# One transformer layer on one core: partial-array products made whole, and the FFN's products moved ahead in TensorE's order

## The chip, the cores and the metric

One NeuronCore of a Trainium2 chip runs the whole program. The metric is the device time of one execution in microseconds; lower is better. The engines are TensorE (PE, with its weight loads as PEld), VectorE (DVE), ScalarE (ACT), GpSimd (POOL) and SyncE (SP), each with its own instruction order.

## The reference

The input is 8 sequences of 1024 tokens of width 256. Two blocks follow one another, each with a residual and a layer norm without weights. The attention is over the heads of one token (16 by 16 logits for each token), and the FFN is applied to the half of the tokens that score highest.

```python
q = rope(x @ Wq + bq);  k, v = split((x @ Wdown + bdown) @ Wup + bup)   # 16 heads of 16
att = softmax(einsum('bthd,btgd->bthg', q, k) / 4)      # across heads, token by token
x = layernorm(x + einsum('bthg,btgd->bthd', att, v) @ Wout + bout)
scores = x @ w_router                                   # top 512 of 1024 per sequence
h = gelu(x[top] @ W1 + b1)                              # 256 -> 1024
x = layernorm(x.at[top].add(sigmoid(top_scores) * (h @ W2 + b2)))
```

Both q and k of a token are turned by the same rotation, which leaves their product unchanged, and the kernel doesn't apply it.

## The kernel before

The 8192 tokens are cut into 64 tiles of 128 tokens, 8 tiles to a sequence (a batch, b). The program is one software pipeline over i: in iteration i each engine works on several tiles at different stages, tile i at the first stage, tile i - 1 at the next one, and so on. `tile(i, lag)` gives tile i - lag. Each engine runs its own copy of the loop, in an order that is written out by hand, and semaphores tie the engines together.

- TensorE, iteration i: `project(i)` (down-projection to 64 columns into psKV, L293; a bias product of 3 rows, L287, in `bias_rows`, and the query projection, L309, into psQ); `attention_out(i-4)` (bias, two transposes of the residual L325, output projection L329 into psW); the transpose of the score column of tile i-5 (L361); `project_values(i)` (L316); the counting for the rank of tile i-6 (L376); hidden units that are due (L387); row blocks that are due (bias, then L398); `sum_values(i-3)` (32 passes of transposing, L338, in two halves of 16); the turning of the chosen rows (8 transposes, L409).
- VectorE, iteration i: the sum over each head's products (the reduce, L704) and the maximum (L707) of tile i-2; for tile i-3 the reciprocal, the probabilities and the two products with the values (L724); `plus_sb` from a row block (L734); the variance of tile i-4 (L741); a share of GpSimd's product; the comparisons of tile i-5 (L775, L777).
- ScalarE, iteration i: copies of `oT_sb` (i-4, L429), `latT_sb` and `q_sb` (i); `row_sb` (i-4, L449); the score row (i-5, L457); `kv_sb` (i, L463); the square with its sum (i-4, L469); `out_sb` (i-5, L476); squares and scaling of finished FFN rows; 16 exponentials, one a head (i-2, L493); gelus that are due (L528); for the chosen rows of a batch the scaling (L534), the exponential for the gate (L538) and the copies to `chosenT` (L543).
- GpSimd, iteration i: the power and the score of tile i-5 (L564, L567), the route, two scatters of rows to DRAM (L586), the scaling factor of finished rows, the product of queries and keys of tile i-1 (L613), and the writing of finished rows to the output (L621).
- SyncE loads input tiles, stores finished tiles and loads the chosen rows.

When the FFN's pieces of batch b are due stands in `plan(b)`, counted from r = 8b + 13: before the change, load at r+4, turn (with the scaling of the chosen rows) at r+5, two hidden units in each of r+6 to r+9, a row block in each of r+10 to r+13; the last two batches have their own times. A step is named here by (i - 13) mod 8, so the hidden pairs stand in steps 6, 7, 0 and 1 and the row blocks in steps 2 to 5.

PSUM is used without a second buffer in two places that matter: `project(T)` waits until `kv_sb` of the tile before is copied, and `attention_out(T)` until `row_sb` of the tile before is.

Of the kernel before, what the change touches and what calls it, by code (L numbers as in the profile page):

```python
# [16 lines left out]
def build_layer(nc, xT, Wq, Wdown, bdown, Wup, Wout, biases, w_router, W1, b1, W2, out,  # L17
# [28 lines left out]
    def plan(b):  # L46
# [3 lines left out]
        usual = {"route": r + 1, "scatter": slots(tiles, r + 1, 2), "load": r + 4, "turn": r + 5,  # L50
# [6 lines left out]
        if b == B - 2:  # L57

            usual["scatter"] = slots(tiles, r + 1, 3)
            usual["load"], usual["turn"] = r + 3, r + 4  # L60
# [35 lines left out]
    with ExitStack() as ctx:  # L96
# [10 lines left out]
        wdown_sb = sb("wdown_sb", [P, KD, L])  # L107
# [16 lines left out]
        bias_parts = sb("bias_parts", [3, NB], BF16)  # L124
        ones_parts = sb("ones_parts", [3, P], BF16)
# [119 lines left out]
        def _(sp):  # L245
# [5 lines left out]
            sp.dma_start(wdown_sb[:], Wdown.rearrange("(a k) n -> k a n", a=KD)).then_inc(down_loaded, 16)  # L251
# [33 lines left out]
        def _(pe):  # L285
# [45 lines left out]

            def sum_values(T):
# [15 lines left out]
            for i in range(LASTS):  # L348
                T = tile(i, 0)
                if T is not None:  # L350
                    project(T)
                T = tile(i, 4)
                if T is not None:
                    attention_out(T)
                T = tile(i, 5)
                if T is not None:

                    pe.wait_ge(score_ready, T + 1)
                    wait(pe, q_copied, min(i, NT - 1) + 1)
                    wait(pe, row_copied, T)  # L360
                    pe.matmul(psQ[:, 384:512], row_sb[:, T % YR, SCORE:SCORE + 1].broadcast_to([P, P]), ident[:],  # L361
                              start=True, stop=True, is_transpose=True).then_inc(row_made, 1)
# [16 lines left out]
                for b, f in due("hidden", i):  # L379
                    n = b * FT + f  # L380
                    if n == 0:
                        pe.wait_ge(rest_loaded, 48)
                    wait(pe, hid_ready, n - 1)
                    if f < 2:
                        pe.wait_ge(chosenT_copied, KD * (b + 1))
                    for a in range(KD):
# [435 lines left out]
```

## Time and profile before

| | |
|---|---|
| median of 3 runs | 891.24 us (890.24 to 893.0) |
| profiled execution, its own time | 891.63 us |
| its span, first to last instruction | 889.8 us |
| mean granted TensorE clock | 0.976 of 2.4 GHz |
| busy: PE, DVE, POOL, ACT | 791.8, 761.7, 696.0, 658.9 us |
| instructions: PE, DVE, ACT, POOL | 4363, 861, 2932, 359 |

The span leaves out 1.8 us around the instructions. Busy times are those of the whole program: its beginning has no FFN yet and its end has no attention any more, so a share of the span says little about a steady batch. Four engines are busy for more than 70% each and pass every tile on to one another several times.

### The profile page before, as it was taken

What the parts mean: (1) busy time and instruction counts of PE and PEld (TensorE: products, weight loads), DVE (VectorE), ACT (ScalarE), POOL (GpSimd) and SP (SyncE); (2) the same over time, 40 slices, a digit from 0 to 9 for tenths busy, and PEclk for the clock granted to TensorE, in tenths of its full rate; (3) what the DMA queues carried; (4) which work ended last, traced back from release to release, by engine and by line L of the source; (5) the groups of instructions that cost most, each with busy time, mean ns of one, the idle gap of its engine ahead of it and who ended that gap; (6) DMA issues with size and microseconds to landing.
All of it is one profiled execution on the core that took longest, in us unless ns stands there. A gap on an engine that the chain in (4) does not pass through costs nothing. (4 is left out here: it accounts for less than half of the span.)

```text
span 889.8 us, 14823 instructions
## 1 busy us (share of the span) xinstructions
PE 791.8 (89%) x4363; PEld 574.7 (65%) x4363; DVE 761.7 (86%) x861; ACT 658.9 (74%) x2932; POOL 696.0 (78%) x359
## 2 busy tenths in 40 slices
PE   7497887778999998999999999999999998999893
PEld 3275665566667766786668766786668765775652
DVE  7999999999998999799998998799998999892100
ACT  2469877656998689977997788977997789865321
POOL 4368888899888999799987998799997999734602
PEclk9999999899999999999999998999999999999998
DMA  2300000110011110010101110111101110101200
GB/s 62 119 13 25 25 25 25 37 54 19 25 36 31 55 36 31 31 61 31 37 31 33 58 36 25 33 58 36 36 25 36 56 36 23 39 25 43 66 7 24
DMA packets 30328, 33.43 MB, mean 38 GB/s; under 512 B 4850, under 2 KB 27488, under 8 KB 30248
## 3 DMA queue, kind: packets, MB, share of 16 engines
q1 hardware_dynamic: 24874, 23.22, 8.2%
q0 software_dynamic: 4608, 8.48, 2.8%
q10 hardware_dynamic: 766, 0.79, 0.3%
q8 instruction: 35, 0.57, 0.3%
q14 instruction: 45, 0.37, 0.1%
HBM read 15.61 MB, written 21.10 MB: 41 GB/s over the span
## 5 line engine op out<-in xcount | busy, mean ns | idle before, releaser
L613 POOL TENSOR_TENSOR qk_prod<-q_sb,kv_sb 128x4096 f32<-128x4096 f32 (+3 forms) x64 | 509.8, 7965 | 25.0 <-ACT kv_sb L463 15.5
L493 ACT ACTIVATE expo<-logits,neg_max 128x16 f32<-128x16 f32 x1024 | 298.6, 294 | 8.6 <-DVE neg_max L707 8.3
L724 DVE TENSOR_TENSOR pv_prod<-psD,kv_sb 128x2048 f32<-128x2048 f32 x128 | 287.2, 2285 | 2.2
L704 DVE TENSOR_REDUCE logits<-qk_prod 128x256 f32<-128x4096 f32 x64 | 282.6, 4415 | 1.6 <-issue 1.3
L338 PE MATMUL psO<-ident,pv_prod 128*128 128x128 f32 x2048 | 249.9, 282 | 36.8 <-DVE pv_prod L724 36.8
L338 PEld LDWEIGHTS psO<-ident,pv_prod 128*128 128x128 f32 x2048 | 239.3, 146 | 60.4 <-issue 51.8
L493 ACT ACTIVATION_READ_ACCUMULATOR expo<-logits,neg_max 128x1 f32 x1024 | 192.8, 188 | 0.0
L387 PE MATMUL psF<-chosenT,w_sb 128*128 128x512 f32 x256 | 119.5, 612 | 2.3 <-ACT chosenT L543 2.1
L398 PE MATMUL psF<-w_sb,hidT 128*128 128x256 f32 x512 | 119.1, 386 | 0.0
L564 POOL TENSOR_TENSOR row_sb<-var,minus_half 128x2 f32<-128x2 f32 x64 | 46.1, 721 | 83.5 <-DVE var L741 82.8
L398 PEld LDWEIGHTS psF<-w_sb,hidT 128*128 128x128 f32 x512 | 94.6, 190 | 15.4
L329 PE MATMUL psW<-wout_sb,oT_sb 128*128 128x257 f32 x256 | 69.7, 395 | 20.4 <-ACT oT_sb L429 20.4
L586 POOL DMA_INDIRECT chosen_dram<-row_sb,route x64 | 65.0, 1016 | 26.1 <-issue 13.1
L387 PEld LDWEIGHTS psF<-chosenT,w_sb 128*128 128x128 f32 x256 | 47.8, 194 | 54.8 <-issue 53.8
L316 PE MATMUL psKV<-wup_sb,latT_sb 65*128 65x512 f32 x128 | 70.1, 630 | 10.9 <-ACT latT_sb L435 10.9
L309 PE MATMUL psQ<-wq_sb,xT_sb 128*128 128x258 f32 x256 | 76.7, 424 | 0.0
L734 DVE SCALAR_TENSOR_TENSOR plus_sb<-psF,gate,chosen_x 128x256 f32<-128x256 f32 x32 | 15.3, 479 | 71.1 <-PE psF L398 71.1
L449 ACT ACTIVATE row_sb<-psW,q_sb 128x257 f32<-128x257 f32 x64 | 30.5, 477 | 61.0 <-PE psW L329 61.0
L329 PEld LDWEIGHTS psW<-wout_sb,oT_sb 128*128 128x128 f32 x256 | 44.1, 192 | 29.1 <-ACT oT_sb L429 24.9
L463 ACT ACTIVATE kv_sb<-psKV 128x512 f32<-128x512 f32 x64 | 38.3, 598 | 26.5 <-PE psKV L316 26.5
L309 PEld LDWEIGHTS psQ<-wq_sb,xT_sb 128*128 128x128 f32 x256 | 45.5, 198 | 13.5 <-issue 1.5
L775 DVE TENSOR_SCALAR_CACHE_REDUCE beats<-score_row,row_sb 128x128 bf16<-128x128 f32 (+3 forms) x64 | 51.5, 804 | 2.1 <-ACT score_row L457 2.0
(108 smaller groups left out, 849.6 us busy)
## 6 DMA issues: line engine op xcount, KB each, us to landing
xT_sb<-xT SPq DMA_DIRECT2D x64, 128.0 KB, 2.1
out<-out_sb SPq DMA_DIRECT2D x64, 128.0 KB, 2.0
chosen_x<-chosen_dram SPq DMA_DIRECT2D x32, 130.0 KB, 2.5
w_sb<-W SPq DMA_DIRECT2D x2, 1024.0 KB, 6.3
chosen_dram<-row_sb,route POOLq DMA_INDIRECT x64, 2.4
out<-plus_sb,target POOLq DMA_INDIRECT x32, 2.5
wq_sb<-Wq ACTq DMA_DIRECT2D x1, 257.0 KB, 3.3
wout_sb<-Wout ACTq DMA_DIRECT2D x1, 256.0 KB, 5.1
```

The source lines that it names most:

```text
L309: mm = pe.matmul(psQ[:, 0:QE], xT_sb[:, T % XR, a, :], wq_sb[:, a, :], start=False, stop=(a == KD - 1))
L316: pe.matmul(psKV[:], latT_sb[:], wup_sb[:], start=True, stop=True).then_inc(kv_made, 1)
L329: mm = pe.matmul(psW[:, 0:E], oT_sb[:, a, :], wout_sb[:, a, :], start=False, stop=(a == KD - 1))
L338: mm = pe.matmul(psO[:, a * P:(a + 1) * P], pv_prod[:, g * D + a * P:g * D + (a + 1) * P], ident[:], start=(g == 0 and a == 0), stop=(g == ...
L387: mm = pe.matmul(psF[f % 2][:], w1_sb[:, a, f * P:(f + 1) * P], chosenT[:, a, :], start=(a == 0), stop=(a == KD - 1))
L398: mm = pe.matmul(psF[s % 2][:, 0:D], hidT[:, f, s * P:(s + 1) * P], w2_sb[:, f, :], start=False, stop=(f == FT - 1))
L493: e = nc.scalar.activation(expo[:, u, h * H:(h + 1) * H], logits[:, u, h * H:(h + 1) * H], ACT.Exp, bias=neg_max[:, u, h:h + 1], accum_out ...
L586: pool.indirect_dma_start(chosen_dram[b % 2], bass.IndirectOffsetOnAxis(route[:, b % 2, n:n + 1], 0), row_sb[:, T % YR, :], None, bounds_c ...
L613: pool.tensor_tensor(products(T, 0, hp), heads(q_sb[:, T % QR, 0:hp * DH], 0, hp), keys(T, 0, hp), ALU.mult).then_inc(qk_pool, 1)
L704: dve.tensor_reduce(logits[:, R_ % 2, :], qk_prod[:, R_ % 2, :].rearrange("p (n d) -> p n d", d=DH), AX.X, ALU.add).then_inc(logits_ready, 1)
L724: dve.tensor_tensor(pv_prod[:, g0 * D:g1 * D].rearrange("p (g h d) -> p g h d", g=HALF, h=H), weight[:, g0:g1, :].unsqueeze(3).broadcast_t ...
L775: dve.tensor_scalar(beats[:, T % 2, 0:(n + 1) * P], score_row[:, 0:(n + 1) * P], own, float(P * (TB - 1 - n)), ALU.is_ge, ALU.add, accum_o ...
```

## The change

It has five parts.

- Products on a part of the array are made whole. The down-projection's weights get 64 zero columns (128 instead of 64), and the bias product has 128 rows instead of 3, of which 125 are zero.
- TensorE's order: turning and row blocks come right after `project`; hidden pairs in steps 7, 0 and 1 too (`hidden_early`), while the pair of step 6 and those of iterations from 64 on stay where all were. In an iteration with such a pair or a row block (`row_early`) the score's transpose comes ahead of `attention_out`.
- ScalarE's order: the copies to `chosenT`, `out_sb`, squares and scaling of finished rows come ahead of `row_sb`, and in early iterations the score row and the gelus as well; half of the exponentials comes ahead of `row_sb`, half behind the square.
- The scaling of the chosen rows and the gate's exponential become a stage of their own (`apply`), at r+5; turning goes to r+6. For the last two batches `apply` is at r+4 and r+3, turning at r+5.
- VectorE's variance goes behind the comparisons.

```diff
-        usual = {"route": r + 1, "scatter": slots(tiles, r + 1, 2), "load": r + 4, "turn": r + 5,
+        usual = {"route": r + 1, "scatter": slots(tiles, r + 1, 2), "load": r + 4, "apply": r + 5, "turn": r + 6,
...
-            usual["load"], usual["turn"] = r + 3, r + 4
+            usual["load"], usual["apply"], usual["turn"] = r + 3, r + 4, r + 5
...
-            usual["scatter"], usual["load"], usual["turn"] = {r + 1: tiles}, r + 1, r + 4
+            usual["scatter"], usual["load"], usual["apply"], usual["turn"] = {r + 1: tiles}, r + 1, r + 3, r + 5
...
+    def hidden_early(i):
+        return i < NT and (i - RANK) % TB in (7 % TB, 8 % TB, 9 % TB)
+    def row_early(i):
+        return bool(hidden_early(i) or due("rows", i))
...
-        wdown_sb = sb("wdown_sb", [P, KD, L])
+        wdown_sb = sb("wdown_sb", [P, KD, P])
-        bias_parts = sb("bias_parts", [3, NB], BF16)
-        ones_parts = sb("ones_parts", [3, P], BF16)
+        bias_parts = sb("bias_parts", [P, NB], BF16)
+        ones_parts = sb("ones_parts", [P, P], BF16)
...
-            sp.dma_start(wdown_sb[:], Wdown.rearrange("(a k) n -> k a n", a=KD)).then_inc(down_loaded, 16)
+            sp.dma_start(wdown_sb[:, :, 0:L], Wdown.rearrange("(a k) n -> k a n", a=KD)).then_inc(down_loaded, 16)
...
-                    mm = pe.matmul(psKV[0:L, 0:P], wdown_sb[:, a, :], xT_sb[:, T % XR, a, :],
+                    mm = pe.matmul(psKV[:, 0:P], wdown_sb[:, a, :], xT_sb[:, T % XR, a, :],
...
                 if T is not None:
                     project(T)
+                turn(i)
+                if hidden_early(i):
+                    form_hidden(i)
+                form_rows(i)
+                if row_early(i):
+                    turn_score(i)
                 T = tile(i, 4)
                 if T is not None:
                     attention_out(T)
-                T = tile(i, 5)
-                if T is not None:
-                    pe.wait_ge(score_ready, T + 1)
...
+                if not row_early(i):
+                    turn_score(i)
...
-                for b, f in due("hidden", i):
...
-                for b, s in due("rows", i):
...
+                if not hidden_early(i):
+                    form_hidden(i)
                 T = tile(i, 3)
                 if T is not None:
                     sum_values(T)
-                for b in due_batch("turn", i):
...
+            def exponents(T, h0, h1):
+                u = T % 2
+                if h0 == 0:
+                    act.wait_ge(max_ready, T + 1)
+                    wait(act, probs_ready, T - 1)
+                for h in range(h0, h1):
...
+                for b in due_batch("turn", i):
+                    wait(act, hid_made, b * FT)
+                    for a in range(KD):
+                        act.wait_ge(chosenT_made, KD * b + a + 1)
+                        nc.scalar.activation(chosenT[:, a, :], psF[a][:], ACT.Copy, scale=0.5
+                                             ).then_inc(chosenT_copied, 1)
                 T = tile(i, 5)
...
+                if row_early(i):
+                    copy_row(i)
+                if hidden_early(i):
+                    activate_hidden(i)
+                T = tile(i, 4)
+                if T is not None:
+                    if tile(i, 2) is not None:
+                        exponents(tile(i, 2), 0, HALF)
+                    act.wait_ge(attn_made, T + 1)
...
+                if not row_early(i):
+                    copy_row(i)
...
                 T = tile(i, 2)
                 if T is not None:
+                    exponents(T, H - HALF if tile(i, 4) is not None else 0, H)
...
+                if not hidden_early(i):
+                    activate_hidden(i)
-                for b in due_batch("turn", i):
+                for b in due_batch("apply", i):
...
+            dve.memset(wdown_sb[:, :, L:P], 0.0)
+            dve.memset(bias_parts[:], 0.0)
...
-                if A is not None:
-                    dve.wait_ge(squared1, A + 1)
...
                 if Z is not None and pool_heads(i) < H:
...
+                if A is not None:
+                    dve.wait_ge(squared1, A + 1)
...
-                for b in due_batch("turn", i - 1):
+                for b in due_batch("apply", i - 1):
```

`turn`, `form_hidden`, `form_rows` and `turn_score` on TensorE, and `activate_hidden` and `copy_row` on ScalarE, hold the lines that stood in place before, unchanged.

## Rows read from the trace of the kernel before

**Rows 1.** Busy time by engine: one stretch before the FFN; eight steps, summed.

```profile
112.40:124.80 12.40, 9.71 (x56) 7.95 (x55) 12.30 (x12) 9.30 (x47) 11.09 (x4) 0.86 0.07 22
...
sum 98.50, PE 94.69 PEld 69.39 DVE 92.16 ACT 82.59 POOL 87.48; mean PE 11.84 PEld 8.67 DVE 11.52 ACT 10.32 POOL 10.94
```

**Rows 2.** VectorE in order of time, steps 7 to 2: start, us, work [idle before].

```profile
325.33 4.42 DVE L704 TENSOR_REDUCE logits<-qk_prod 128x256 f32<-128x4096 f32 x1
...
336.86 4.41 DVE L704 TENSOR_REDUCE logits<-qk_prod 128x256 f32<-128x4096 f32 x1
...
347.53 4.41 DVE L704 TENSOR_REDUCE logits<-qk_prod 128x256 f32<-128x4096 f32 x1
...
360.68 4.42 DVE L704 TENSOR_REDUCE logits<-qk_prod 128x256 f32<-128x4096 f32 x1
...
374.35 0.48 DVE L734 SCALAR_TENSOR_TENSOR plus_sb<-psF,gate,chosen_x 128x256 f32<-128x256 f32 x1 [3.64 <-PE psF L398]
...
376.31 4.42 DVE L704 TENSOR_REDUCE logits<-qk_prod 128x256 f32<-128x4096 f32 x1
```

**Rows 3.** TensorE in order of time: a hidden pair; value sums, `project`, output projection.

```profile
332.05 3.68 PE L387 MATMUL psF<-chosenT,w_sb 128*128 128x512 f32 x8
335.57 3.66 PE L338 MATMUL psO<-ident,pv_prod 128*128 128x128 f32 x32
...
397.51 3.66 PE L338 MATMUL psO<-ident,pv_prod 128*128 128x128 f32 x32
401.09 0.65 PE L293 MATMUL psKV<-xT_sb,wdown_sb 128*64 128x128 f32 x4
401.68 0.28 PE L287 MATMUL psQ<-bias_parts,ones_parts 3*128 3x258 bf16 x1
401.88 1.14 PE L309 MATMUL psQ<-wq_sb,xT_sb 128*128 128x258 f32 x4
402.96 0.28 PE L287 MATMUL psW<-bias_parts,ones_parts 3*128 3x257 bf16 x1
...
403.44 1.03 PE L329 MATMUL psW<-wout_sb,oT_sb 128*128 128x257 f32 x4
404.31 0.27 PE L361 MATMUL psQ<-ident,row_sb 128*128 128x128 f32 x1
```

**Rows 4.** TensorE's weight loads in the same stretch.

```profile
402.95 0.09 PEld L287 LDWEIGHTS psW<-bias_parts,ones_parts 3*128 3x128 bf16 x1 [0.33 <-issue]
```

**Rows 5.** ScalarE in order of time: gelus of step 6, then step 7.

```profile
327.07 1.28 ACT L528 ACT_TABLE_LOAD   x1
328.36 1.27 ACT L528 ACTIVATE hidT<-psF,b_sb 128x512 f32<-128x512 f32 x2
...
331.13 0.48 ACT L449 ACTIVATE row_sb<-psW,q_sb 128x257 f32<-128x257 f32 x1 [0.72 <-PE psW L329]
331.50 0.27 ACT L457 ACTIVATE score_row<-psQ 128x128 f32<-128x128 f32 x1
332.10 0.60 ACT L463 ACTIVATE kv_sb<-psKV 128x512 f32<-128x512 f32 x1 [0.33 <-PE psKV L316]
332.59 0.41 ACT L469 ACTIVATE square_junk<-row_sb 128x256 f32<-128x256 f32 x1
...
334.31 1.28 ACT L493 ACT_TABLE_LOAD   x1
```

**Rows 6.** The page's costliest groups: count, busy us, mean ns of one.

```profile
L493 ACT ACTIVATE expo<-logits,neg_max 128x16 f32<-128x16 f32 x1024 | 298.6, 294 | 8.6 <-DVE neg_max L707 8.3
```

**Rows 7.** GpSimd in order of time: step 3, and the last scatter.

```profile
386.93 0.72 POOL L564 TENSOR_TENSOR row_sb<-var,minus_half 128x2 f32<-128x2 f32 x1 [0.64 <-DVE var L741]
...
390.85 8.35 POOL L613 TENSOR_TENSOR qk_prod<-q_sb,kv_sb 128x3840 f32<-128x3840 f32 x1
...
830.69 0.98 POOL L586 DMA_INDIRECT chosen_dram<-row_sb,route  x1 [0.30 <-issue]
```

**Rows 8.** TensorE in order of time, the last batch's turning.

```profile
840.58 1.55 PE L409 MATMUL psF<-ident,chosen_x 128*128 128x128 f32 x8 [2.01 <-ACT chosen_x L534]
```

More of the change, by code:

```diff
@@ L403, in _ @@
                     sum_values(T)
-                for b in due_batch("turn", i):
-                    wait(pe, plus_ready, b * KS)
-                    for s in range(KS):
-                        pe.wait_ge(y_ready, b * KS + s + 1)
-                        for a in range(KD):
-                            mm = pe.transpose(psF[a][:, s * P:(s + 1) * P], chosen_x[:, b % 2, s, a * P:(a + 1) * P],
-                                              ident[:])
-                            if s == KS - 1:
-                                mm.then_inc(chosenT_made, 1)
         @block.scalar
@@ L423, in _, with activate_hidden, copy_row @@
             act.wait_ge(bdown_loaded, 16)
+            def activate_hidden(i):
+                for b, f in due("hidden", i):
+                    if b == 0 and f == 0:
+                        act.wait_ge(rest_loaded, 48)
+                    act.wait_ge(hid_made, b * FT + f + 1)
+                    wait(act, proc_made, b * KS)
+                    nc.scalar.activation(hidT[:, f, :], psF[f % 2][:], ACT.Gelu_apprx_tanh, bias=b1_sb[:, f:f + 1]
+                                         ).then_inc(hid_ready, 1)
+            def copy_row(i):
+                T = tile(i, 5)
+                if T is not None:
+                    act.wait_ge(row_made, T + 1)
+                    if T % TB == 0:
+                        wait(act, compared, T)
+                    n = T % TB
+                    nc.scalar.activation(score_row[:, n * P:(n + 1) * P], psQ[:, 384:512], ACT.Copy
+                                         ).then_inc(row_copied, 1)
+            def exponents(T, h0, h1):
[4 more added lines that the diff above has]
+                for h in range(h0, h1):
+                    e = nc.scalar.activation(expo[:, u, h * H:(h + 1) * H], logits[:, u, h * H:(h + 1) * H],
+                                             ACT.Exp, bias=neg_max[:, u, h:h + 1], accum_out=row_sum[:, u, h:h + 1])
+                if h1 == H:
+                    e.then_inc(exp_ready, 1)
             for i in range(LASTS):
@@ L522, in _ @@
                                          ).then_inc(w2_centred, 1)
-                for b, f in due("hidden", i):
-                    if b == 0 and f == 0:
-                        act.wait_ge(rest_loaded, 48)
-                    act.wait_ge(hid_made, b * FT + f + 1)
-                    wait(act, proc_made, b * KS)
-                    nc.scalar.activation(hidT[:, f, :], psF[f % 2][:], ACT.Gelu_apprx_tanh, bias=b1_sb[:, f:f + 1]
-                                         ).then_inc(hid_ready, 1)
-                for b in due_batch("turn", i):
+                if not hidden_early(i):
+                    activate_hidden(i)
+                for b in due_batch("apply", i):
                     for s in range(KS):
@@ L539, in _ @@
                                          ).then_inc(gate_exped, 1)
-                    wait(act, hid_made, b * FT)
-                    for a in range(KD):
-                        act.wait_ge(chosenT_made, KD * b + a + 1)
-                        nc.scalar.activation(chosenT[:, a, :], psF[a][:], ACT.Copy, scale=0.5
-                                             ).then_inc(chosenT_copied, 1)
         @block.gpsimd
```

126 lines of the change are left out of this document (63 added, 63 removed).

## The prediction

> **What bounds the kernel now.** I read the mean granted clock first (0.976, so almost all of TensorE's time is at 2.4 GHz), then the chain that ended last, which covers only the last 70 us, and then went to one steady batch: busy times by step, the timelines of VectorE, TensorE, ScalarE and GpSimd, and the waits. A step is named by (i - 13) mod 8. In one batch of 98.5 us TensorE is busy 94.7, VectorE 92.2, GpSimd 87.5, ScalarE 82.6 [rows 1]. Two engines stand near the whole time, so neither can be relieved alone.
>
> The reduces of VectorE (L704) are the beat. From one to the next is 11.53 us in step 7, 10.67 in step 0, 13.15 in step 1 and 15.63 in step 2, where 3.64 are a wait for the first row block on TensorE; those four make 50.98 [rows 2]. In the other four steps VectorE runs without a gap that matters. TensorE gets late in steps 5 to 1 (transposes, hidden pairs and table loads pile up) and VectorE pays for it in one lump in step 2.
>
> Before the FFN begins VectorE is 12.30 of 12.40 us busy although a part of that stretch runs at the 1.2 GHz level (granted 0.86 on the mean) [rows 1]. What TensorE saves there is worth nothing.
>
> **The change part by part.** *Whole-array products.* Four passes of the 64-column down-projection stand 0.59 us apart from the next product, where passes of the same size in the value sums take 3.58/32 = 0.112, so 0.45 for four. A bias product takes 0.20 or 0.21. The query projection takes 1.08, the output projection, with the same shapes but for one column, 0.87 [rows 3]. The weight load of a 3-row bias product begins only after 0.33 us without any load [rows 4], whereas a load of 128 by 128 runs under the product ahead of it. So a product on a part of the array is walled off on both sides. Whole, I take the down-projection at 0.45, the query projection at 0.87 and a bias at 0.11 (half of one pass of the output projection, 0.87/4; an estimate; bounds 0 and 0.21). Gains: 0.14 + 0.09 + 0.21 in `project`, 0.10 to 0.15 in `attention_out`, 0.3 in a row block: near 0.6 us a tile, 4.8 us a batch and 1.2 for its four row blocks, 6 in all. TensorE then needs 94.7 - 6 = 88.7 of a batch and is no longer the beat. The bounds of that gain are 0 (rival 2) and 7.
>
> The Trainium skill, "TensorE: Matmul & The Clock Gate", Part 3 (What overlaps and what doesn't), has a weight load overlap a product in flight only where it goes to another group of rows. By that rule the whole-array load would be the one that waits, and the sum would hold nothing for this part. The trace does not agree: the 32 passes of the value sums, each with its own whole-array load, follow one another in 0.112 us [rows 3]. The rule stays as rival 2.
>
> The filling of the new zeros is two passes on VectorE before the loop, at most three times the 0.48 of a pass of 257 columns [rows 5], so 0 to 1.4; I take 0, since the first projection waits for its input's transfer.
>
> *Row blocks and three hidden pairs ahead of the output projection.* The row block now follows `project`, so it ends some 5 us after TensorE's step starts (1.43, a bias, and 16 passes like the four that take 0.87 in the output projection), and VectorE wants it 10.03 after its reduce starts (the wait of 3.64 begins there) [rows 2]. The 3.64 of step 2 go: step 2 costs 11.99 by VectorE's own work.
>
> TensorE's step now starts when the value sums of the step before end: second product ready at 10.03, half of the 3.58 behind it, so 11.8 after the reduce, close to the next reduce.
>
> *ScalarE in an early pair.* This is where the gain is given back. In steps 7, 0 and 1 ScalarE copies the score row, applies gelu, does half of the exponentials, and only then copies `row_sb` and `kv_sb` and takes the square. TensorE: `project` 0.45 + 0.11 + 0.87 = 1.43, the pair 335.57 - 332.05 = 3.52 [rows 3], the score transpose 0.27 with its hand-over: 5.25 after the step starts. Then ScalarE, for steps 0 and 1, where the exponentials' table was active: score row 0.27, load 1.30, two gelus 1.27, load 1.30 [rows 5], eight exponentials of 0.294 with their reads overlapped, 2.33 [rows 6], row copy 0.37, and `kv_sb` 0.60: 12.7. `project` of the next tile waits for that copy, so each of these steps takes 12.7 us, whatever VectorE could do. The square ends at 5.25 + 0.27 + 1.30 + 1.27 + 1.30 + 2.33 + 0.37 + 0.49 + 0.5 (0.41 in its row, and the read-out of its sum) = 13.1, and VectorE's variance (L741), moved behind the comparisons but still within the step, waits for it; the next reduce is queued behind the variance, and so is GpSimd's power for the score. Step 7 comes straight after the late pair of step 6, so gelu's table is still there: one load less, square at 11.7.
>
> VectorE's steps: 7 becomes 12.1 (was 11.53); 0 becomes 13.1 (10.67; TensorE starts 0.2 ahead of the reduce); 1 becomes 12.7 (13.15); 2 becomes 12.1 (15.63). Sum 50.0 against 50.98: 1.0 us less a batch. Two table loads a batch go.
>
> *The variance behind the comparisons.* GpSimd takes power, score, two scatters and the product: 390.85 - 386.93 = 3.92, then 8.35, in all 12.3 [rows 7]. It starts when the variance is done, which is now the end of VectorE's step. In steps 3 and 4 VectorE needs about 12.1, so GpSimd sets 12.3 in those with the long form of the product: +0.2 a batch. Its lead before was the time of the comparisons. Bounds: 0 (short products) and 0.3 in each of four steps, 1.2.
>
> *Turn a step later, `apply` by itself.* In step 6 turning sits where TensorE has slack (88.7 of 98), and the copies of `chosenT` end before the late pair. I cost it at nothing; without that slack it is the 1.5 us of the eight transposes [rows 8], and the late pair would be next.
>
> *Tail.* TensorE is the bound from the last two batches' FFN on. Eight row blocks lose 0.3 each: 2.4. Four attention steps lose 0.2 each: 0.8. Ahead of the last hidden stage TensorE waits 2.01 us for scaled rows [rows 8]; with `apply` two steps earlier the rows are scaled when loaded, the last scatter having ended at 831.7 [rows 7], but the table load for the gate's exponential now stands ahead of the copies. I take 1.5 of the 2.01 as gained (bounds 0 and 2). Sum 4.7.
>
> **Sum.** Six batches at -1.0 and +0.2, -4.8; tail -4.7: 9.5 us off the profiled execution's 891.6 gives 882. The median of the runs is 0.4 below that execution, so I leave it at 882.
>
> **Rivals.** *1. ScalarE's chain is shorter than I make it and VectorE never waits.* Then a batch is VectorE's own work: 98.5 less its waits, near 94: 4.9 less, times six, 29, with the tail 34: 857. Half of that is 870. For it: VectorE has room only there. Against it: every term of the 13.1 is a row, and the order is fixed.
>
> *2. Whole arrays save nothing*, as the load may wait for another reason (the type changes there too). Then `project` keeps 0.44 more, three steps a batch lengthen by that, 8 us over six batches, and the tail loses 3: 893, no change. Against it: the same load waits stand around the 64-column product, which is fp32 like its neighbours.
>
> *3. Slower: step 7 pays its table load too, and what follows is late.* One mechanism: the early pair holds back the square, the square the variance, the variance GpSimd's power and product, that one the reduce. It costs 1.3 us a batch if the table is loaded in step 7, and any further lateness x in each of three steps costs 18x. It decides from x = 0.5 (9 us) on. If the pair of steps 0 and 1 cost a whole microsecond more than here and step 7 its load, 882 + 12 + 8 = 902. For it: ScalarE has two waits for other engines in that path, both in a fixed order. Against it: now, with copies and squares between gelu and the next exponential, only one load comes there [rows 5], so these copies leave the table alone.
>
> *4. The clock.* With TensorE's idle share going from 4 to near 10%, stretches at 1.2 GHz like those before the FFN may come in the steady part. They would cost only where TensorE's 5.25 us in the early pairs are hit: up to 8 us, 890.
>
> **How the numbers follow.** Forecast as worked out (876 to 888.5): 0.55. Rival 1, whole or in part (under 876): 0.18. Rival 2: 0.10. Rival 3: 0.11. Rival 4: 0.06. Likeliest 882. A measurement here tells about 0.3% (2.7 us) from no change: faster is under 888.6, slower above 893.9. Faster: 0.55 + 0.18 + a part of rivals 2 to 4, 0.76. Same: 0.12. Slower: 0.12. The range leaves out the far end of rival 1 and the upper end of rival 3: 864 to 894; the likeliest case alone has 876 to 888.
>
> **What would show it.** Right: weight loads of bias products without idle time ahead of them; the query projection at 0.87; no wait of the plus (L734) for row blocks in the steady part; VectorE waiting for the square in step 0 by some 2.5 us and in step 1 by 1; TensorE's `project` waiting for the copy of `kv_sb` in steps 1 and 2; two table loads fewer in each batch. Wrong: a batch near 94 us (rival 1); bias products still at 0.20 (rival 2); a table load in step 7 or GpSimd without idle time in all steps (rival 3); clock slices under full in the steady part (rival 4).

## The result, and the profile after

The changed kernel takes 889.08 us in the median of seven runs (887.08 to 890.1), the kernel before 892.77 beside it: ratio 0.9962, 95% interval 0.9945 to 0.9978. That is 3.7 us less where 9.5 were forecast. Between the two profiled executions the gain is smaller still, 889.8 to 888.2 us of span (891.6 to 890.0 of own time), so the traces are compared on 1.6 us. By the limits that the forecast sets itself (faster under 888.6, slower over 893.9) this counts as no change, though the interval is clear of 1.

First the steady batch, to set beside [rows 1]: busy times of the eight steps from 329.40 us on, the line of step 0 and the sum (columns: stretch, its length, busy time of PE, PEld, DVE, ACT, POOL with counts, granted clock, DMA share, GB/s).

```profile
341.35:354.47 13.12, 11.61 (x71) 8.32 (x71) 10.66 (x14) 11.30 (x47) 11.18 (x5) 1.00 0.13 42
...
sum 98.30, PE 89.68 PEld 70.21 DVE 92.34 ACT 79.15 POOL 88.14; mean PE 11.21 PEld 8.78 DVE 11.54 ACT 9.89 POOL 11.02
```

TensorE fell from 94.69 to 89.68 us of a batch, 5.0 of the 6 forecast, and yet the batch is only 0.2 us shorter here (98.3, 97.8 in every second batch, against 98.5). By the starts of VectorE's reduces, steps 7, 0, 1 and 2 last 11.95, 13.12, 12.83 and 12.51 (11.89 in every second batch); the forecast has 12.1, 13.1, 12.7 and 12.1.

Whole arrays did nearly what was forecast. TensorE in order of time, to set beside [rows 3]:

```profile
341.29 0.61 PE L301 MATMUL psKV<-xT_sb,wdown_sb 128*128 128x128 f32 x4
341.73 0.27 PE L295 MATMUL psQ<-bias_parts,ones_parts 128*128 128x258 bf16 x1
341.84 1.04 PE L317 MATMUL psQ<-wq_sb,xT_sb 128*128 128x258 f32 x4
342.72 3.60 PE L370 MATMUL psF<-chosenT,w_sb 128*128 128x512 f32 x8
...
354.05 0.68 PE L301 MATMUL psKV<-xT_sb,wdown_sb 128*128 128x128 f32 x4 [0.65 <-ACT kv_sb L542]
```

From start to start the down-projection takes 0.44 (0.59 before), the bias product 0.11 (0.20), the query projection 0.88 (1.08). The weight load of a bias product follows the loads ahead of it without the idle time of [rows 4]:

```profile
341.62 0.10 PEld L295 LDWEIGHTS psQ<-bias_parts,ones_parts 128*128 128x128 bf16 x1
```

The last row of the fence on TensorE is the forecast wait of `project` for the copy of `kv_sb`. What delays that copy is ScalarE's chain in step 0, beside [rows 5]:

```profile
346.46 0.28 ACT L467 ACTIVATE score_row<-psQ 128x128 f32<-128x128 f32 x1 [1.75 <-PE psQ L347]
346.75 1.28 ACT L457 ACT_TABLE_LOAD   x1
348.05 1.26 ACT L457 ACTIVATE hidT<-psF,b_sb 128x512 f32<-128x512 f32 x2
349.33 1.28 ACT L476 ACT_TABLE_LOAD   x1
...
352.97 0.46 ACT L534 ACTIVATE row_sb<-psW,q_sb 128x257 f32<-128x257 f32 x1
353.32 0.58 ACT L542 ACTIVATE kv_sb<-psKV 128x512 f32<-128x512 f32 x1
353.80 0.41 ACT L548 ACTIVATE square_junk<-row_sb 128x256 f32<-128x256 f32 x1
```

Score row, load, two gelus, load, eight exponentials, row, keys, square: the order and, within 0.1 us, the durations of the forecast (the eight exponentials fill the time from the second load to the row). On VectorE, beside [rows 2], the wait for the row block is gone, and the variance (L827) waits for that square:

```profile
329.40 4.42 DVE L754 TENSOR_REDUCE logits<-qk_prod 128x256 f32<-128x4096 f32 x1
...
341.35 4.42 DVE L754 TENSOR_REDUCE logits<-qk_prod 128x256 f32<-128x4096 f32 x1
...
354.33 0.22 DVE L827 SCALAR_TENSOR_TENSOR var<-var_factor,squares,psD 128x2 f32<-128x2 f32 x1 [2.36 <-ACT square_junk L548]
354.47 4.41 DVE L754 TENSOR_REDUCE logits<-qk_prod 128x256 f32<-128x4096 f32 x1
...
367.17 0.22 DVE L827 SCALAR_TENSOR_TENSOR var<-var_factor,squares,psD 128x2 f32<-128x2 f32 x1 [1.10 <-ACT square_junk L548]
367.30 4.41 DVE L754 TENSOR_REDUCE logits<-qk_prod 128x256 f32<-128x4096 f32 x1
```

2.36 us in step 0 and 1.10 in step 1; forecast were "some 2.5" and 1.

Step 2 alternates because GpSimd's product does. Its product of step 2, of one and the same shape, in two batches that follow one another:

```profile
371.40 8.32 POOL L660 TENSOR_TENSOR qk_prod<-q_sb,kv_sb 128x3840 f32<-128x3840 f32 x1
...
469.68 7.33 POOL L660 TENSOR_TENSOR qk_prod<-q_sb,kv_sb 128x3840 f32<-128x3840 f32 x1
```

Behind the long one VectorE's next reduce waits 0.53 us and step 2 takes 12.51 us; behind the short one it doesn't wait, and step 2 takes 11.89. The same holds in the batch ahead of these two and in the two behind them. Of steps 3 and 4, one has the long product and takes 12.5.

Table loads, from the groups of instructions, are 20 and 18 in the loop:

```profile
L457 ACT ACT_TABLE_LOAD x20 | 25.7, 1283 | 0.4
L476 ACT ACT_TABLE_LOAD x18 | 23.1, 1283 | 0.3
```

Before they were 26 and 24: twelve fewer, two in each of six batches, as forecast.

So steps 7, 0 and 1 went as forecast, and a large part of the miss must lie elsewhere. The reduces of the same iteration in both kernels divide the span into four (us; the forecast for the third is five batches at -0.8):

| stretch, between reduces | before | after | change | forecast |
|---|---|---|---|---|
| start to iteration 18 (before the FFN) | 204.46 | 206.19 | +1.73 | 0 |
| 18 to 24 (first batch's early pairs) | 73.32 | 75.19 | +1.87 | -0.8 |
| 24 to 64 (five batches) | 495.05 | 491.40 | -3.65 | -4.0 |
| 64 to the end | 116.97 | 115.42 | -1.55 | -4.7 |

Iterations 20 and 64 are where steps 7 and 3 begin in the first and in the last batch.

*Before the FFN.* VectorE and GpSimd of the changed kernel, iteration 17 and its end:

```profile
193.22 0.21 DVE L827 SCALAR_TENSOR_TENSOR var<-var_factor,squares,psD 128x2 f32<-128x2 f32 x1
...
206.19 4.42 DVE L754 TENSOR_REDUCE logits<-qk_prod 128x256 f32<-128x4096 f32 x1 [0.98 <-issue]
```

```profile
193.51 0.72 POOL L611 TENSOR_TENSOR row_sb<-var,minus_half 128x2 f32<-128x2 f32 x1 [0.69 <-DVE var L827]
...
197.44 8.31 POOL L660 TENSOR_TENSOR qk_prod<-q_sb,kv_sb 128x3840 f32<-128x3840 f32 x1
```

GpSimd's power now waits 0.69 us for the later variance; its product ends at 205.75, and VectorE's reduce, which needs that product, starts 0.98 after the variance. In the kernel before, GpSimd took the power up at once and the product ended in time:

```profile
192.09 0.76 POOL L564 TENSOR_TENSOR row_sb<-var,minus_half 128x2 f32<-128x2 f32 x1
...
196.06 8.30 POOL L613 TENSOR_TENSOR qk_prod<-q_sb,kv_sb 128x3840 f32<-128x3840 f32 x1
```

The same happens once more in iteration 14 (13.06 us against 12.45). Together that is the 1.7.

*First batch and tail.* Three products of TensorE in the changed kernel take far longer than their like, each behind a long wait:

```profile
214.16 6.44 PE L393 MATMUL psO<-ident,pv_prod 128*128 128x128 f32 x32 [5.09 <-DVE pv_prod L774]
```

```profile
793.18 5.35 PE L393 MATMUL psO<-ident,pv_prod 128*128 128x128 f32 x32 [3.42 <-DVE pv_prod L774]
...
838.13 1.54 PE L356 MATMUL psF<-ident,chosen_x 128*128 128x128 f32 x8 [1.02 <-ACT chosen_x L586]
842.61 16.59 PE L370 MATMUL psF<-chosenT,w_sb 128*128 128x512 f32 x32 [2.94 <-ACT chosenT L503]
```

The value sums take 3.66 elsewhere. The granted clock of the stretches in question (windows view, columns as above):

```profile
213.00:219.80 6.80, 5.64 (x27) 5.67 (x28) 6.80 (x8) 5.96 (x30) 3.67 (x4) 0.50 0.00 0
793.30:796.70 3.40, 3.40 (x17) 3.40 (x17) 3.40 (x7) 3.40 (x21) 0.00 (x0) 0.50 0.02 5
841.10:847.90 6.80, 5.29 (x7) 2.21 (x8) 0.01 (x1) 3.84 (x6) 3.07 (x5) 0.50 0.11 39
```

All three are at the lower level, 1.2 GHz. Ahead of the last transposes, TensorE's wait for scaled rows is 1.02 us instead of the 2.01 of [rows 8]: half of it gained, not 1.5; and the next wait, for the copies of `chosenT`, is 2.94 us where it was 2.15. Iteration 20, the first with an early pair, takes 14.66 us where step 7 has 11.95 later. In the kernel before, three such stretches stand behind iteration 18 while TensorE has work:

```profile
212.43 5.33 PE L338 MATMUL psO<-ident,pv_prod 128*128 128x128 f32 x32 [3.34 <-DVE pv_prod L724]
...
844.27 15.47 PE L387 MATMUL psF<-chosenT,w_sb 128*128 128x512 f32 x32 [2.15 <-ACT chosenT L543]
```

One of 3.4 us lies in the same value sums as the first of the changed kernel and costs little (iterations 18 to 24 take 73.32 us, and 73.15 in the run below that adds 48 products of zeros to it, where these sums happen to run at the full clock). One of 6.8 stands at 540.1, around which two steps take 25.95 us where they take 23.82 in the batch before, so 2.1 us of its time. One of 3.4 stands at 843.9, in the last hidden stage.

### The profile page after: what moved, and what is told of

It reads as the page before. It is cut to its first block and busy times, and to the rows that moved or that the text cites. A ratio compares the mean times of both kernels' runs of the same rounds, so it can differ in the third digit from the quotient of the medians.

```text
span 888.2 us, 14813 instructions
## 1 busy us (share of the span) xinstructions
PE 753.5 (85%) x4363; PEld 586.5 (66%) x4363; DVE 762.6 (86%) x863; ACT 638.6 (72%) x2920; POOL 696.7 (78%) x359
## 5 line engine op out<-in xcount | busy, mean ns | idle before, releaser
L660 POOL TENSOR_TENSOR qk_prod<-q_sb,kv_sb 128x4096 f32<-128x4096 f32 (+3 forms) x64 | 510.6, 7977 | 24.7 <-ACT kv_sb L542 16.0
L393 PE MATMUL psO<-ident,pv_prod 128*128 128x128 f32 x2048 | 266.2, 289 | 85.3 <-DVE pv_prod L774 85.3
L393 PEld LDWEIGHTS psO<-ident,pv_prod 128*128 128x128 f32 x2048 | 242.7, 149 | 112.3 <-issue 91.4
L476 ACT ACTIVATION_READ_ACCUMULATOR expo<-logits,neg_max 128x1 f32 x1024 | 195.7, 191 | 0.0
L383 PE MATMUL psF<-w_sb,hidT 128*128 128x256 f32 x512 | 115.4, 379 | 0.0
L633 POOL DMA_INDIRECT chosen_dram<-row_sb,route x64 | 64.9, 1014 | 26.1 <-issue 13.1
L324 PE MATMUL psKV<-wup_sb,latT_sb 65*128 65x512 f32 x128 | 69.2, 622 | 12.3 <-ACT latT_sb L492 12.3
L467 ACT ACTIVATE score_row<-psQ 128x128 f32<-128x128 f32 x64 | 17.4, 272 | 76.1 <-PE psQ L347 75.8
L317 PE MATMUL psQ<-wq_sb,xT_sb 128*128 128x258 f32 x256 | 69.5, 395 | 0.0
L337 PE MATMUL psW<-wout_sb,oT_sb 128*128 128x257 f32 x256 | 66.3, 381 | 0.1
L301 PE MATMUL psKV<-xT_sb,wdown_sb 128*128 128x128 f32 x256 | 41.8, 287 | 14.3 <-ACT kv_sb L542 8.7
L457 ACT ACTIVATE hidT<-psF,b_sb 128x512 f32<-128x512 f32 x64 | 41.3, 685 | 16.0 <-PE psF L370 15.8
L486 ACT ACTIVATE oT_sb<-psO 128x256 f32<-128x256 f32 x64 | 24.1, 376 | 38.7 <-PE psO L393 38.7
```

The costliest lines, as they stand in the source:

```text
L317: mm = pe.matmul(psQ[:, 0:QE], xT_sb[:, T % XR, a, :], wq_sb[:, a, :], start=False, stop=(a == KD - 1))
L324: pe.matmul(psKV[:], latT_sb[:], wup_sb[:], start=True, stop=True).then_inc(kv_made, 1)
L337: mm = pe.matmul(psW[:, 0:E], oT_sb[:, a, :], wout_sb[:, a, :], start=False, stop=(a == KD - 1))
L383: mm = pe.matmul(psF[s % 2][:, 0:D], hidT[:, f, s * P:(s + 1) * P], w2_sb[:, f, :], start=False, stop=(f == FT - 1))
L393: mm = pe.matmul(psO[:, a * P:(a + 1) * P], pv_prod[:, g * D + a * P:g * D + (a + 1) * P], ident[:], start=(g == 0 and a == 0), stop=(g == ...
L476: e = nc.scalar.activation(expo[:, u, h * H:(h + 1) * H], logits[:, u, h * H:(h + 1) * H], ACT.Exp, bias=neg_max[:, u, h:h + 1], accum_out ...
```

## The experiments

Theory A: the early pairs' ScalarE chain (gelu's table, the exponentials' table, eight exponentials ahead of the square) holds VectorE and gives back what whole arrays and early row blocks gain. Theory B, added to it once the traces were read: the rest of the miss is stretches at the lower clock level behind TensorE's long waits. Rivals stand in the expectations. The kernel before has a median of 892.4 to 893.2 us beside each set of runs.

**Each part by itself.** Whole arrays alone, in the kernel before:

```diff
-        wdown_sb = sb("wdown_sb", [P, KD, L])
+        wdown_sb = sb("wdown_sb", [P, KD, P])
-        bias_parts = sb("bias_parts", [3, NB], BF16)
-        ones_parts = sb("ones_parts", [3, P], BF16)
+        bias_parts = sb("bias_parts", [P, NB], BF16)
+        ones_parts = sb("ones_parts", [P, P], BF16)
...
```

> The kernel before with whole-array products alone, every order as it was. Theory A (the early pairs give the gain back: ScalarE's chain of score row, two table loads, gelus and half the exponentials holds the square, and VectorE's variance waits for it): without early pairs the square stays early, TensorE's 6 us a batch come off VectorE's wait for the row block (3.6 us in step 2), and a batch falls from 98.5 to about 94.5 us: 862 to 868 us in all. Theory B (the half-clock stretches, more of them when TensorE idles more, eat the gain): no better than the changed kernel, 885 to 890. Theory C (GpSimd, started later by the moved variance, is the bound): the variance is in its old place here, so also near 865; the run with early pairs and the old place of the variance would tell A from C.

Measured 881.48 us, ratio 0.9848 (0.9809 to 0.9886). Whole arrays carry a gain of about 12 us, between the ranges of the two theories. There are stretches at 1.2 GHz in its steady part. TensorE and ScalarE show another reason why it is less than theory A has, where step 1 ends and step 2 begins:

```profile
365.03 1.14 PE L329 MATMUL psW<-wout_sb,oT_sb 128*128 128x257 f32 x4 [1.73 <-ACT oT_sb L429]
```

```profile
362.15 1.28 ACT L528 ACT_TABLE_LOAD   x1
363.44 1.26 ACT L528 ACTIVATE hidT<-psF,b_sb 128x512 f32<-128x512 f32 x2
364.60 0.38 ACT L429 ACTIVATE oT_sb<-psO 128x256 f32<-128x256 f32 x1
```

TensorE comes sooner and waits 1.73 us for the copy of its value sums, which stands behind gelu's table and two gelus (such waits sum to 29.3 us over the run, 20.4 in the kernel before). The row blocks, behind the output projection in this order, stay late: step 2 keeps 14.7 to 17.0 us.

The other parts without whole arrays (the five shapes above put back in the changed kernel):

> The changed kernel with the partial-array products put back (64 columns, 3 rows), all orders as changed. Theory A: TensorE's project takes 0.45 us more on the path of each early pair, so steps 0 and 1 take 13.2 us instead of 12.8, a batch 99.5 instead of 98.1, and the tail loses its 1.4 us of faster row blocks: 898 to 902, slower than before. Theory B: TensorE idles less, so the clock is granted more of the time (mean above 0.97) and the time is at or under that of the changed kernel, 885 to 890.

Measured 896.0, ratio 1.0024 (1.001 to 1.0038). Steps 7, 0 and 1 take 13.02, 13.07, 13.07, a little better than expected, and the time lies between the two theories' ranges, nearer to A's. The new order alone is a small loss; whole arrays make up some 7 us for it (896.0 to 889.1).

**Without early pairs.** In the changed kernel:

```diff
-        return i < NT and (i - RANK) % TB in (7 % TB, 8 % TB, 9 % TB)
+        return False
```

> The changed kernel with all four hidden pairs late, behind the counting as in the kernel before (row blocks, turning and the score's transpose as changed). Theory A: VectorE no longer waits for the square in steps 7, 0 and 1 (0.4, 2.4 and 1.0 us a batch go), a batch falls from 98.1 to 94 to 95 us: 866 to 872 although every pair pays two table loads again. Theory B: no gain against the changed kernel, 886 to 890. Theory C (GpSimd): VectorE's waits move from the square to GpSimd's product, batch 97 or more, 882 to 886.

Measured 869.21, ratio 0.9724 (0.9695 to 0.9753): 20 us better than the change. Steps 7 and 0 are back at 11.54 and 10.67, step 2 keeps 11.9 to 12.2 (12.9 in the last batch). What is left of the new orders is worth 12 us on top of whole arrays, and it comes from step 2, where the wait for the row block is gone; that the row blocks' place alone does this no run shows. The early pairs, in this order on ScalarE, are not worth having.

Early pairs in steps 7 and 1 only (`8 % TB` taken out):

> The changed kernel with early pairs in steps 7 and 1 only; those of steps 6 and 0 are late, so each early pair stands right behind a late one and finds gelu's table loaded: four loads a batch instead of six. Theory A: step 0 falls from 13.1 to about 10.7 us, step 1 stays near 13 because TensorE starts it 1.2 us late (its square then at about 12.9), a batch at 95.5 to 96: 873 to 878. Theory B: no gain, 886 to 890.

Measured 875.37, ratio 0.9801 (0.9776 to 0.9826). The pair of step 0, with the two table loads a batch that it brings, costs 13.7 us of the 20, near six batches by 2.45, what step 0 grows by.

**What in the early pair is late.** First the tables (gelu replaced by the identity, so that the FFN's part of the output differs):

```diff
-                    nc.scalar.activation(hidT[:, f, :], psF[f % 2][:], ACT.Gelu_apprx_tanh, bias=b1_sb[:, f:f + 1]
+                    nc.scalar.activation(hidT[:, f, :], psF[f % 2][:], ACT.Identity, bias=b1_sb[:, f:f + 1]
```

> The changed kernel with the identity in place of gelu, so that the output's FFN part differs and no table is loaded in the batches; the order of all work stays. Theory A (the two loads of 1.3 us ahead of the exponentials are what makes the early pairs late): ScalarE's chain in steps 0 and 1 falls from 12.7 to 10.1 us, VectorE no longer waits for the square, steps 7, 0, 1 near 11.6, 11.5, 12.5, a batch near 95.5, the run 868 to 875. If it is TensorE's 3.5 us for the pair ahead of the score transpose, and not the tables: 885 to 890.

Measured 869.04, ratio 0.9731 (0.9708 to 0.9755). Step 0 takes 10.7 to 10.8 us, and no variance waits. TensorE's pair ahead of the score transpose is still there, so that is not what holds the step.

Then the order on ScalarE, with all tables and all work kept:

```diff
-                    if tile(i, 2) is not None:
+                    if tile(i, 2) is not None and not hidden_early(i):
                         exponents(tile(i, 2), 0, HALF)
...
-                    exponents(T, H - HALF if tile(i, 4) is not None else 0, H)
+                    exponents(T, H - HALF if tile(i, 4) is not None and not hidden_early(i) else 0, H)
```

> The changed kernel, but in the steps with an early pair ScalarE does all sixteen exponentials after the copies of the row and of the keys and the square, instead of eight ahead of them. No work is added or left out. Theory A (the square, held back by a table load and eight exponentials, holds VectorE): the square is 3.6 us earlier, no wait of VectorE for it, steps 7, 0 and 1 near 11.6, 10.8 and 12.6, the run 868 to 873 us. If the pair on TensorE, or the late exponentials, hold the step: 880 to 890.

Measured 869.37, ratio 0.9735 (0.9709 to 0.9761). ScalarE in step 0 of this kernel:

```profile
340.69 0.28 ACT L467 ACTIVATE score_row<-psQ 128x128 f32<-128x128 f32 x1 [1.39 <-PE psQ L347]
340.98 1.28 ACT L457 ACT_TABLE_LOAD   x1
342.28 1.26 ACT L457 ACTIVATE hidT<-psF,b_sb 128x512 f32<-128x512 f32 x2
343.43 0.48 ACT L534 ACTIVATE row_sb<-psW,q_sb 128x257 f32<-128x257 f32 x1
343.79 0.61 ACT L542 ACTIVATE kv_sb<-psKV 128x512 f32<-128x512 f32 x1
344.26 0.44 ACT L548 ACTIVATE square_junk<-row_sb 128x256 f32<-128x256 f32 x1
344.81 1.28 ACT L476 ACT_TABLE_LOAD   x1
```

From score row to square are 3.6 us instead of 7.3, and no variance waits for the square any more. The early pairs cost nothing in this order, and gain nothing either: the run without them is as fast. The copies between gelu and the exponentials load no table. The Trainium skill, "ScalarE: Activation LUTs", section "Table sets: the hidden batching unit", has copy and identity in every set; the trace agrees, with two loads in this step and none at the copies.

**The variance's place.** Ahead of the query share again, in the changed kernel (the block with `dve.wait_ge(squared1, A + 1)` moved up in front of `if Z is not None and pool_heads(i) < H:`):

> The changed kernel with the variance back where it stood, ahead of the query share and the comparisons. Theory A (the square that comes late behind an early pair's tables holds VectorE): the wait of VectorE for the square ends when it ended, but 0.7 to 1.9 us of share and comparisons now stand behind it, in steps 7, 0 and 1: +3.3 us a batch there, -0.8 in steps 3 and 4 and -1.7 in all before the FFN, so 897 to 903 us. Theory V (moving the variance is itself what costs): faster than the changed kernel, 875 to 885.

Measured 901.63, ratio 1.0095 (1.0069 to 1.012). VectorE at the end of step 1, with share and comparisons now behind the wait:

```profile
369.06 0.22 DVE L791 SCALAR_TENSOR_TENSOR var<-var_factor,squares,psD 128x2 f32<-128x2 f32 x1 [2.48 <-ACT square_junk L548]
```

So with early pairs the move earns 12.5 us, and it is not the variance's late place that holds this kernel; without early pairs:

> No early pair, and the variance back ahead of the share. Theory A with the small cost of the moved variance (GpSimd's power starts 1 to 2 us later and its gap shows on the next reduce): steps 1, 3 and 4 lose 1.2, 0.3 and 0.3 us against the run without early pairs, 1.7 us come back before the FFN: 858 to 863 us. If moving the variance was worth something for itself (fewer waits on the square): 869 to 875.

Measured 865.72, ratio 0.9695 (0.9672 to 0.9718): 3.5 better than with the variance behind, but 2.7 above the range that was expected. The 1.7 us before the FFN came back (its iteration 18 starts at 204.00, 2.0 sooner than in the run without early pairs), and steps 3 and 4 lost 0.3 to 0.5. Step 1 fell from 12.9 to 11.7 or 12.2, but step 2 rose to 13.4 or 12.9 by a wait of the variance for the square (1.41 or 0.86 us), which was not expected.

**The clock.** Products of zeros into unused columns of `psO` keep TensorE at work where it waited; nothing is left out:

```diff
+            def fill(n):
+                for _ in range(n):
+                    pe.matmul(psO[:, 256:384], zeros_b[:], zeros_b[:], start=True, stop=True, skip_group_check=True)
...
+                    if T < 18 or T >= NT - 3:
+                        fill(32)
                     sum_values(T)
```

> The changed kernel with 32 products of zeros into unused columns ahead of the value sums of the first 18 tiles and of the last 3, where TensorE waits 2.5 to 5 us for VectorE; nothing is left out. Theory B (the half-level stretches that follow such waits cost the first batch 2.9 us and the tail 3 to 5): no half-level stretch near 213 and 793 us, first batch's step after the quad back from 14.66 to 11.8, 881 to 885 us. If the stretches don't come from the waits, or cost nothing there: 888 to 892.

Measured 891.3, ratio 0.9979 (0.9966 to 0.9992), a miss. The clock's mean rose to 0.987, but 32 products were too few ahead of tile 15, so a stretch stayed at 214.3, and ahead of tiles 16, 17 and 63, where TensorE has no time to spare, they delayed the value sums by up to their own length (1.8 us). The next try put them elsewhere:

```diff
+                    if due_batch("turn", i) == [B - 1]:
+                        fill(48)
                     form_hidden(i)
...
+                    fill(32 if T < 15 else 64 if T == 16 else 40 if T == NT - 2 else 0)
                     sum_values(T)
```

> The changed kernel with products of zeros only where TensorE waits: 32 ahead of the value sums of the first 15 tiles, 64 ahead of those of tile 16 (its wait was 5.09 us), 40 ahead of those of tile 62 (3.42), 48 ahead of the last hidden stage (2.94). Theory B (the half-level stretches behind these waits are a part of what the forecast missed): value sums near 214 and 793 us at 3.7 instead of 6.44 and 5.35, the last hidden stage near 14 instead of 16.59, the step at 229 us 12 instead of 14.66: 882 to 885 us. If the stretches stay or hide behind other work: 888 to 891.

Measured 889.06, ratio 0.9956 (0.9942 to 0.9971), a miss again, and by an error of one tile: the wait of 5.09 us is ahead of tile 15, which got no products. TensorE of this kernel:

```profile
214.27 6.52 PE L397 MATMUL psO<-ident,pv_prod 128*128 128x128 f32 x32 [5.10 <-DVE pv_prod L781]
...
228.75 3.74 PE L389 MATMUL psO<-zeros_b 128*128 128x128 bf16 x64
```

The value sums stayed slow and the 64 products delayed iteration 20 to 18.32 us, 3.66 more. But the tail, from the reduce of iteration 64 to the end, fell from 115.42 to 111.8. The same products in the kernel without early pairs and with the variance ahead:

> No early pair, variance ahead of the share, and the same products of zeros. Theory B: the half-level stretches near 213, 769 and 817 us go: 3 to 5 us off the 865.7 of the run without them, 860 to 863. If they cost nothing: 865 to 867.

Measured 866.06, ratio 0.9693 (0.9664 to 0.9722), the same error: 3.5 lost in iteration 20 (15.00 against 11.53), 3.9 won in the tail. With the tile put right in the changed kernel:

```diff
-                    fill(32 if T < 15 else 64 if T == 16 else 40 if T == NT - 2 else 0)
+                    fill(64 if T == 15 else 40 if T == NT - 2 else 0)
```

> The changed kernel with products of zeros in three places: 64 ahead of the value sums of tile 15 (the wait of 5.09 us; the runs before filled its neighbours and left this one), 40 ahead of those of tile 62, 48 ahead of the last hidden stage. Theory B: the value sums near 214 us fall from 6.44 to 3.7, the step at 229 us from 14.66 to 11.5 or 12, the tail from its last common reduce on from 115.4 to 111.8: 882 to 884 us. If the lateness of that step has another cause: 885 to 886, from the tail alone.

Measured 883.99, ratio 0.9905 (0.9886 to 0.9924), 5.1 us better than the change. TensorE of this kernel at the three places:

```profile
208.66 3.73 PE L389 MATMUL psO<-zeros_b 128*128 128x128 bf16 x64
213.87 1.94 PE L397 MATMUL psO<-ident,pv_prod 128*128 128x128 f32 x16 [1.47 <-DVE pv_prod L781]
215.97 1.97 PE L397 MATMUL psO<-ident,pv_prod 128*128 128x128 f32 x16 [0.17 <-DVE pv_prod L781]
```

```profile
835.80 2.84 PE L389 MATMUL psO<-zeros_b 128*128 128x128 bf16 x48
838.91 14.32 PE L370 MATMUL psF<-chosenT,w_sb 128*128 128x512 f32 x32 [0.26 <-ACT chosenT L510]
```

The sums end as soon as VectorE's products allow, iteration 20 takes 12.30 instead of 14.66, iterations 18 to 24 take 72.84 us instead of 75.19, and the tail 111.86. The kernel before with the 48 products ahead of its last hidden stage:

> The kernel before with 48 products of zeros ahead of its last hidden stage, the one place of its tail with a half-level stretch (3.4 us long). Theory B: the stage falls from 15.47 to near 14.3, 1.0 to 1.5 us off. So the change's tail is worth 3.3 to 4 us at an equal clock, against the 4.7 forecast. If the clock is no part of it: no change, and the tail was worth 1.6 for another reason.

Measured 891.32, ratio 0.9994 (0.9979 to 1.0009); the medians don't tell it from no change, its trace does:

```profile
844.28 13.95 PE L393 MATMUL psF<-chosenT,w_sb 128*128 128x512 f32 x32
```

13.95 instead of 15.47, and a tail of 115.83 instead of 116.97. With the clock at full level in both tails up to the last hidden stage, the change's tail is worth 4.0 us. Of these the products themselves cost the kernel before 0.4 (its hidden stage starts 4.06 us behind the turning, 3.69 without them), which leaves 3.6.

**The version the runs point to**: no early pair, variance ahead, products only at tile 62 and ahead of the last hidden stage:

> No early pair, variance ahead of the share, products of zeros only ahead of tile 62's value sums and the last hidden stage. Theory B: 3.5 to 4 us off the run without them, 861.5 to 863 us. If they cost nothing: 865 to 866.

Measured 862.01, ratio 0.9664 (0.9645 to 0.9684). It beats both kernels, by 30 and 27 us.

## Why the forecast missed

**Right.** *Whole arrays*: 5.0 us of TensorE's batch where 6 were forecast. The three terms of `project` came within 0.03 us; a row block gained 0.20 (from its bias to the next product 3.76 us before, 3.56 after), not 0.3. It was about 12 us of the run alone, 7 in the new order. Rival 2 falls. By the rule cited from the Trainium skill ("TensorE: Matmul & The Clock Gate", Part 3) nothing would have been gained; the whole-array load of a bias product has no idle time ahead of it here, where the 3-row load had 0.33 us, so the measurement decides against it for these loads. *Row blocks*: no wait of the plus for them in the steady batch. *The early pairs' chain*: steps 7, 0, 1 within 0.15 us of their forecast, the waits within 0.15, the table loads to the number. That this chain gives the gain back was only worked out in the forecast; four runs show it now: taking all three pairs out, taking out that of step 0, taking out the tables, and moving eight exponentials behind the square return 14 to 20 us. Rivals 1 and 3 fall: the variance does wait, and step 7 loads no table.

**Wrong.** The forecast has 9.5 us, the profiled executions 1.6. The steps that failed, with what each cost:

1. *The clock, rival 4.* The forecast looked for stretches at 1.2 GHz in the steady part only, where none came, and took the first batch and the tail at full level. They stood exactly there: 2.35 us in the first batch and 3.56 in the tail (after against the run with products of zeros), 5.9 in all. In the traces each follows a wait of TensorE of 2.9 to 5.1 us, and goes when that wait is filled. Against that stand 3.8 us which the kernel before had lost to its own stretches, 0.2 at 212, 2.1 at 540.1 and 1.5 in its last hidden stage, so that 2.1 are left. What the stretch of the first batch costs depends on what follows: behind value sums of 5.1 to 5.2 us in that place, iteration 20 takes 13.40 us with early pairs in steps 7 and 1 (11.95 in later batches), and 11.54, as in later batches, with the exponentials behind the square.
2. *"Sum six batches at -1.0 and +0.2."* Leaving out those stretches, the five batches from iteration 24 on gained 1.5 us and the first 0.3 at full clock (73.15 to 72.84 in the two runs with products of zeros), 1.8 in place of 4.8, 3.0 missed. The mis-sized term is what GpSimd costs once the variance is late. A step with the long product takes 12.5 us, not 12.3: from GpSimd's power to the end of its product are 12.24 (392.01 to 404.25), as forecast, and hand-overs add some 0.25. Steps 3 and 4 take 24.5 to 24.7 for both, against 24.19 before, so 0.3 to 0.5 a batch instead of 0.2; and step 2, costed at 12.1 by VectorE's work, has the long product in every second batch (12.5), and takes 13.23 in the last. By the forecast's own two numbers, 12.3 against the 24.19 of both steps, the term should have been near 0.4. The first batch had only 12.54 to lose in step 1, not 13.15.
3. *The variance behind the comparisons* was costed for the steady steps and not for the first tiles with scatters, ahead of the FFN, where GpSimd has as little to spare: 1.73 us, once. "What TensorE saves there is worth nothing" was right; that the change costs nothing there was not.
4. *The tail at equal clock*: 3.6 of 4.7, 1.1 missed. Of TensorE's wait for scaled rows 1.0 was gained, not 1.5, and 0.8 lost again at the next wait, for the copies of `chosenT` (2.15 us before, 2.94 after): 0.2 in place of 1.5. The rows come later than the forecast has them: their loads are issued at 833.8 to 835.2 and take 2.1 to 2.7 us to land, and their scaling, at 837.5, stands behind that of a finished row, which waits 2.46 us for GpSimd. The table load for the gate's exponential stands ahead of the copies in both kernels; new between it and them are a square and the scaling of a finished row, 0.79 us.

The four, 2.1, 3.0, 1.7 and 1.1, make up the 7.9. The profiled execution of the kernel before (891.6) is 1.1 us under the median beside the result, that of the change 0.9 over its own; this is why the medians show 3.7 and the profiles 1.6. No run takes that apart. That the measured 889.1 lies near the 890 of rival 4 is chance: that sum was for stretches in the early pairs of the steady part, which did not come, and it had no place for the terms 2 to 4.

**Open.** Why a GpSimd product of one shape takes 7.3 us in some tiles and 8.3 in others, in both kernels; what the stretches at 1.2 GHz in the steady part of the run with whole arrays alone cost it, since its miss has the wait for the copy of the value sums as another cause (the one whole batch without a stretch takes 96.65 us, those with one 96.40 to 99.43); what of the kernel without early pairs is owed to the row blocks, to the turning's new step and to ScalarE's order, each by itself; and whether late exponentials with the variance ahead would beat the last version. The stretches before iteration 18 cost no time that shows: with products of zeros ahead of the value sums of all those tiles iteration 18 started at 205.95 us, against 206.19.

## What to carry to other kernels

Where an engine's order puts a table load and long work ahead of a short operation that another engine waits for, move the short one forward first: here that was worth as much as leaving the early pairs out. When a change gives one engine slack, read what its new waits stand ahead of: the next work behind a long wait may run at the lower clock, and if that work sets the end, its price comes on top of the wait. An instruction moved later in a loop has to be costed in the loop's first rounds as well, where the engine that follows it may have no lead.

## What the runs showed that was not expected

152 products that compute nothing (64, 40 and 48, in three waits) made the kernel 5.1 us faster. Behind the 64, which took 3.73 us, the sums of tile 15 ended at 217.9 us instead of 220.6; and a stretch of 6.8 us at the lower level, in the run that left this one wait alone, came back in the same place (the sums at 6.52 us) although 32 such products stood ahead of the value sums of every tile up to the 14th. Placed where TensorE had no wait, the same products cost their own length: 3.7 us for 64.
